# Experts' lists cut into blocks from their end, behind pads of zero rows written in the first stage

## The edit

Each list now starts 256 rows into its room, and those 256 rows are a pad of zeros (with the positions that the scatters skip). Blocks are counted from the end of a list backwards, so that its first block reaches into the pad instead of its last one beyond the end. The pads lie at fixed places, so their writes need no end of a list: SyncE issues four of them (d_xd[0], d_xd[1], d_xs, d_ys) in each of the rounds 6 to 14 of the first stage, 36 in all, with a source that repeats one row of 272 zeros per partition. The writes behind the lists are gone, as many in number. The tables' steps between lists are computed from each list's first row (one small VectorE operation more), and the source of zeros is a tile of its own, filled at the start.

```diff
--- before.py
+++ after.py
@@ -157,7 +157,8 @@
         ones8 = sb("ones8", [P, E])
         tabx = sb("tabx", [P, 2, NBP], I32)
         tabp = sb("tabp", [P, 2, NBP], I32)
-        tail = sb("tail", [P, 2, E], I32)
+        first = sb("first", [P, 2, E])
+        zt = sb("zt", [P, XW])
         ioti = sb("ioti", [P, NBP], I32)
         iotb = sb("iotb", [P, NBP])
         iot2 = sb("iot2", [P, NBP])
@@ -202,6 +203,7 @@
 
         EORDER = list(range(E))
         FIRST_SPLIT = 2 * E + 2
+        FIRST_PAD = 6
 
         s_const = sem("s_const")
         s_vec = sem("s_vec")
@@ -283,11 +285,7 @@
         s_tb = sem("s_tb")
         s_tb0 = sem("s_tb0")
         s_tab = sem("s_tab")
-        s_tail = sem("s_tail")
-        s_tail2 = sem("s_tail2")
-        s_tail3 = sem("s_tail3")
-
-        s_tail4 = sem("s_tail4")
+        s_pad = sem("s_pad")
         s_xb = [sem(f"s_xb{i}") for i in range(NX)]
         s_yo = [sem(f"s_yo{i}") for i in range(NYB)]
         s_yl = [sem(f"s_yl{i}") for i in range(NYB)]
@@ -319,7 +317,7 @@
         NPL = 7
         W_SUM, W_SG, W_CW = range(2, 5)
         NWT = 4
-        NCONST = 16
+        NCONST = 17
 
         NCN = 4
 
@@ -336,7 +334,6 @@
         xb = [t.rearrange("p (j d) -> p j d", j=2) for t in xb]
         sil = [flat(t)[:, i * 2 * D:(i + 1) * 2 * D] for t, i in ((al, 0), (be, 0), (al, 1))]
         hidB, outB = PS[2:5], PS[5:8]
-        zt = ee[:, :, :].rearrange("p a t -> p (a t)")[:, 0:2 * XW].rearrange("p (j d) -> p j d", j=2)
         yb = [flat(t)[:, i * 2 * D:(i + 1) * 2 * D].rearrange("p (j d) -> p j d", j=2)
               for i in range(2) for t in (kk, vv, tr, dl, nx, x1)]
         assert len(xb) == NX and len(yb) == NYB
@@ -392,32 +389,12 @@
                 load_weights(2)
                 load_weights(3)
 
-            def tails():
+            def pads(e):
 
                 sp.wait_ge(s_zt, 2)
-                for s in range(2):
-                    sp.dma_start(d_xd[s][E * CAP:E * CAP + BLK, :].rearrange("(p j) d -> p j d", p=P), zt
-                                 ).then_inc(s_tail, 16)
-                sp.dma_start(d_xs[E * CAP:E * CAP + BLK, :].rearrange("(p j) d -> p j d", p=P), zt[:, :, 0:D]
-                             ).then_inc(s_tail3, 16)
-                sp.dma_start(d_ys[E * CAP:E * CAP + BLK, :].rearrange("(p j) d -> p j d", p=P), zt[:, :, 0:D]
-                             ).then_inc(s_tail4, 16)
-                sp.wait_ge(s_tab, 1)
-                ends = []
-                for e in range(E):
-                    r = sp.value_load(tail[0:1, 0, e:e + 1], min_val=0, max_val=E * CAP - BLK)
-                    sp.dma_start(d_xd[0][bass.ds(r, BLK), :].rearrange("(p j) d -> p j d", p=P), zt).then_inc(s_tail, 16)
-                    ends.append(r)
-                return ends
-
-            def shared_tails(ends):
-                for r in ends:
-                    sp.dma_start(d_xs[bass.ds(r, BLK), :].rearrange("(p j) d -> p j d", p=P), zt[:, :, 0:D]).then_inc(s_tail3, 16)
-
-            def tail_2(e):
-                r = sp.value_load(tail[0:1, 1, e:e + 1], min_val=0, max_val=E * CAP - BLK)
-                sp.dma_start(d_xd[1][bass.ds(r, BLK), :].rearrange("(p j) d -> p j d", p=P), zt).then_inc(s_tail2, 16)
-                sp.dma_start(d_ys[bass.ds(r, BLK), :].rearrange("(p j) d -> p j d", p=P), zt[:, :, 0:D]).then_inc(s_tail4, 16)
+                for rows, width in ((d_xd[0], XW), (d_xd[1], XW), (d_xs, D), (d_ys, D)):
+                    pad = rows[e * CAP:e * CAP + BLK, :].rearrange("(p j) d -> p j d", p=P)
+                    sp.dma_start(pad, zt[:, 0:width].unsqueeze(1).to_broadcast([P, 2, width])).then_inc(s_pad, 16)
 
             sp.wait_ge(s_wl, NP)
             sp.dma_start(x1[:, :, :], x_v[0]).then_inc(s_xr, 16)
@@ -436,14 +413,13 @@
                 if 0 < i - 3 < NCH:
                     sp.wait_ge(s_h2, n(i - 3 - 1, NT, NT))
                     sp.dma_start(x1[:, :, :], x_v[i - 3]).then_inc(s_xr, 16)
-            ends = tails()
-
-            sp.wait_ge(s_tab, 3)
+                if 0 <= i - FIRST_PAD <= E:
+                    pads(i - FIRST_PAD)
+            sp.wait_ge(s_pad, 16 * 4 * (E + 1))
+            sp.wait_ge(s_tab, 2)
             sp.wait_ge(s_sct[0], 16 * NT * NCH)
-            sp.wait_ge(s_tail, 16 * (E + 2))
 
             first_row = {}
-            LATE = 20
 
             def load_block(b):
                 if b >= NX:
@@ -464,26 +440,19 @@
 
             for b in range(NB + LY):
                 if b == NB1:
-                    sp.wait_ge(s_tab, 5)
+                    sp.wait_ge(s_tab, 4)
                     sp.wait_ge(s_sct[1], 16 * NT * NCH)
-                    sp.wait_ge(s_tail2, 16 * E)
                 if b == 10:
                     sp.wait_ge(s_up, n(NCH - 1, 2, 2))
                 if b < NB:
                     load_block(b)
-                if b == LT - 2:
-                    shared_tails(ends)
-                if b >= LATE and (b - LATE) % 4 == 0 and (b - LATE) // 4 < E:
-                    tail_2((b - LATE) // 4)
                 due = [b - LY] if LY <= b < NB + LY and (b - LY) % NB1 >= LT - LY else []
                 if b % NB1 == LT and b < NB:
                     due = list(range(b - LT, b - LY + 1))
                 for w in due:
                     if w == 0:
                         sp.wait_ge(s_scy, 16 * NT * NCH)
-                        sp.wait_ge(s_tail3, 16 * (E + 1))
                     if w == NB1:
-                        sp.wait_ge(s_tail4, 16 * (E + 1))
                         for k in range(NB1 - NYB, NB1):
                             sp.wait_ge(*landed(k))
                     load_result(w)
@@ -514,11 +483,15 @@
                 last = g.memset(iota8[:, e:e + 1], float(e))
             last.then_inc(s_const, 1)
             for e in range(E):
-                last = g.memset(iotac[:, e:e + 1], float(e * CAP))
+                last = g.memset(iotac[:, e:e + 1], float(e * CAP + BLK))
             last.then_inc(s_const, 1)
             for e in range(E):
-                last = g.memset(tb[:, :, e:e + 1], float(e * CAP))
+                last = g.memset(tb[:, :, e:e + 1], float(e * CAP + BLK))
             last.then_inc(s_const, 1)
+            g.memset(wstep[:, :, E - 1:E], float(E * CAP)).then_inc(s_const, 1)
+            g.memset(zt[:, :], 0.0).then_inc(s_zt, 1)
+            pool.wait_ge(s_zt, 1)
+            g.memset(zt[:, C_POS:C_TOK + 1], SKIP).then_inc(s_zt, 1)
             pool.wait_ge(s_const, NCONST)
 
             def norm_scale(w, c, mvw, nm):
@@ -596,11 +569,6 @@
                 if on(i - 6):
                     shared_scatter(i - 6)
 
-            pool.wait_ge(s_rkh, NCH)
-            pool.wait_ge(s_rkl, NCH)
-            g.memset(zt, 0.0).then_inc(s_zt, 1)
-            pool.wait_ge(s_zt, 1)
-            g.memset(zt[:, :, C_POS:C_TOK + 1], SKIP).then_inc(s_zt, 1)
             scale_o(NCH - 1)
             scale_h2(NCH - 1)
             shared_scatter(NCH - 3)
@@ -927,7 +895,7 @@
             shared_out(y)
             shared_high(z)
             shared_out(z)
-            act.wait_ge(s_tab, 3)
+            act.wait_ge(s_tab, 2)
 
             def last_squares(v):
                 w, q, k = NB1 + v, v // 2, v % 2
@@ -951,7 +919,7 @@
             for t in range(NB + 4):
                 if t < NB:
                     if t == NB1:
-                        act.wait_ge(s_tab, 5)
+                        act.wait_ge(s_tab, 4)
                     act.wait_ge(s_Tx, t + 1)
                     if t >= 2:
                         act.wait_ge(s_hid, t - 1)
@@ -1287,7 +1255,6 @@
             def counted():
 
                 dve.wait_ge(s_pl, NCH * NPL)
-                V.tensor_copy(tail[:, :, :], tb[:, :, :]).then_inc(s_tab, 1)
                 V.tensor_tensor(cnt[:, :, :], tb[:, :, :], iotac[:, :].unsqueeze(1).to_broadcast([P, 2, E]), ALU.subtract).then_inc(s_tb, 1)
 
             for i in range(NCH + 2):
@@ -1370,29 +1337,32 @@
 
             def ends_of(h):
                 V.tensor_tensor_scan(cum[:, h, :], ones8[:, :], nbk[:, h, :], zero[:, 0:1], ALU.mult, ALU.add).then_inc(s_tb, 1)
-                V.tensor_scalar(wstep[:, h, :], nbk[:, h, :], -float(BLK), float(CAP), ALU.mult, ALU.add).then_inc(s_tb, 1)
+                V.scalar_tensor_tensor(out=first[:, h, :], in0=nbk[:, h, :], scalar=-float(BLK), in1=tb[:, h, :],
+                                       op0=ALU.mult, op1=ALU.add).then_inc(s_tb, 1)
                 dve.wait_ge(s_tb, n(h, NTB, 5))
                 V.tensor_tensor(big[h], iotb[:, :].unsqueeze(2).to_broadcast([P, NBP, E]),
                                 cum[:, h, :].unsqueeze(1).to_broadcast([P, NBP, E]), ALU.is_ge).then_inc(s_tb, 1)
-                dve.wait_ge(s_tb, n(h, NTB, 6))
+                V.tensor_tensor(wstep[:, h, 0:E - 1], first[:, h, 1:E], tb[:, h, 0:E - 1], ALU.subtract).then_inc(s_tb, 1)
+                dve.wait_ge(s_tb, n(h, NTB, 7))
 
             def experts_of(h):
```

(21 more changed lines are left out.)

## The computation

```python
x = x + layernorm(rwkv(layernorm(x)))            # x: (8, 2048, 256)
xf = layernorm(x).reshape(-1, 256)               # 16384 tokens
topw, topi = top_k(softmax(xf @ router_w), 2)    # 8 experts
combine = zeros.at[rows, topi].add(topw)
h = silu(einsum('nd,edf->nef', xf, w1))
routed = einsum('ne,ned->nd', combine, einsum('nef,efd->ned', h, w2))
shared = sigmoid(xf @ shared_gate_w) * (silu(gate) * up @ shared_down)
x = x + layernorm(routed + shared)
```

## Where the time went without the edit

| | before |
|---|---|
| time, median of 3 | 1617.3 us (1615.18 to 1617.86) |
| span of the profiled execution | 1700.2 us |
| PE busy | 1531.9 us (90%) |
| DVE busy | 1387.4 us (82%) |
| ACT busy | 1332.3 us (78%) |
| POOL busy | 1058.5 us (62%) |
| DMA queue of plain transfers (q1) | 126.13 MB, 25.2% of 16 engines |
| DMA queue of scatters (q0) | 86.04 MB, 13.9% |
| mean granted TensorE clock | 0.972 |

### Profiler output for the unedited kernel

The page is one execution under the profiler, slowest core; times in us unless marked ns, Lnnn a source line. Parts: engine busy times, 40 slices in busy tenths (PEclk is TensorE's granted clock), DMA queues, the critical chain, the costliest instruction groups (busy, mean ns, idle before and its releaser), DMA issues.

```text
span 1700.2 us, 35246 instructions
## 1 busy us (share of the span) xinstructions
PE 1531.9 (90%) x9960; PEld 1367.7 (80%) x9960; DVE 1387.4 (82%) x3139; ACT 1332.3 (78%) x2768; POOL 1058.5 (62%) x1167
## 2 busy tenths in 40 slices
PE   4889999999999999999999996689898888888882
PEld 3778888888888888888888885579898888878782
DVE  4798998999998999999998986467666668888883
ACT  3788988988988998998988986456565568888883
POOL 1156677667667677676676666635564536666665
PEclk8999999999999999999999997889999989999997
DMA  4113223223223223223223212587786645666661
GB/s 118 38 52 101 90 77 114 90 77 114 80 75 101 78 78 101 79 77 101 81 75 101 68 66 98 199 257 244 240 268 201 198 138 157 191 187 199 196 196 43
DMA packets 122316, 214.42 MB, mean 126 GB/s; under 512 B 19975, under 2 KB 62730, under 8 KB 122128
## 3 DMA queue, kind: packets, MB, share of 16 engines
q1 hardware_dynamic: 90064, 126.13, 25.2%
q0 software_dynamic: 32064, 86.04, 13.9%
HBM read 116.37 MB, written 99.39 MB: 127 GB/s over the span
## 4 chain that ended last, share of the span: by engine, by line
PE 63%; issue 8%; DVE 8%; ACT 6%; another core or an unknown queue 4%; POOL 3%; SPq 1%; DMA 1%; DVEq 1%; ACTq 1%; POOLq 0%
PE PS L1483 44%; PE PS L1701 6%; PE PS L1717 5%; PE PS L1475 3%; PE PS L1682 3%; POOL d_xd L575 2%; PE PS L1547 2%; PE PS L1545 1%; ACT al L966 1%; ACT h2h L970 1%; DVE rkl L1455 1%; POOL out L639 1%; DVE rkl L1453 1%; ACTq L959 1%
## 5 line engine op out<-in xcount | busy, mean ns | idle before, releaser
L575 POOL DMA_INDIRECT d_xd<-h2n,ixs x248 | 310.7, 1253 | 201.4 <-DVE h2n L1210 133.9
L1483 PE MATMUL PS<-hTh,wqh 128*128 128x512 f32 x768 | 306.4, 399 | 15.2 <-ACT kk L676 10.0
L1483 PE MATMUL PS<-hTh,wql 128*128 128x512 f32 x768 | 305.9, 398 | 0.0
L1483 PE MATMUL PS<-hTl,wqh 128*128 128x512 f32 x768 | 305.8, 398 | 0.0
L1483 PEld LDWEIGHTS PS<-hTh,wqh 128*128 128x128 f32 x768 | 146.4, 191 | 49.9 <-ACT kk L676 10.9
L1483 PEld LDWEIGHTS PS<-hTh,wql 128*128 128x128 f32 x768 | 145.9, 190 | 34.5
L1483 PEld LDWEIGHTS PS<-hTl,wqh 128*128 128x128 f32 x768 | 146.4, 191 | 33.4
L582 POOL DMA_INDIRECT d_xs<-ysh,ixs x124 | 132.3, 1067 | 46.1 <-issue 46.1
L1701 PE MATMUL PS<-rkh 128*128 128x256 f32 x284 | 86.3, 304 | 56.1 <-DVE rkl L1455 36.8
L1461 DVE TENSOR_TENSOR h2l<-al,h2h 128x512 fp32r<-128x512 f32 x95 | 65.5, 690 | 69.4 <-ACT h2h L970 49.0
L1717 PE MATMUL PS<-weh,h2h 128*128 x380 | 107.7, 283 | 0.7 <-issue 0.6
(11 more groups left out here) (327 smaller groups left out, 5701.2 us busy)
## 6 DMA issues: line engine op xcount, KB each, us to landing
xin<-in_L_attn_x SPq DMA_DIRECT2D x32, 512.0 KB
x<-in_L_attn_x SPq DMA_DIRECT2D x32, 512.0 KB
wqh<-d_xd SPq DMA_DIRECT2D x60, 272.0 KB
wql<-d_xd SPq DMA_DIRECT2D x60, 272.0 KB
d_xd<-ee SPq DMA_DIRECT2D x18, 272.0 KB
wel<-in_L_ffn_w SPq DMA_DIRECT2D x16, 256.0 KB
d_xd<-h2n,ixs POOLq DMA_INDIRECT x248
kk<-d_xs SPq DMA_DIRECT2D x12, 256.0 KB
```

Source lines behind the costliest of these rows:

```text
L575: g.indirect_dma_start(d_xd[s], bass.IndirectOffsetOnAxis(ap=ixs[:, m % 2, k:k + 1], axis=0), h2n_of(m)[:, j, :], None).then_inc(s_sct[s], 16)
L1483: ins = mm_(out_ap, l, r, start=(k == 0), stop=(k == len(todo) - 1))
```

## Measured

About level: a run takes 0.27% less time than it did.

| | before | after |
|---|---|---|
| time, median of 20 | 1618.04 us (1615.18 to 1619.64) | 1613.29 us (1609.33 to 1622.79) |
| ratio, 95% interval | 1 | 0.9973 (0.9964 to 0.9982) |

The change makes the kernel 4.75 us faster by the medians, 0.27%. The forecast was 9 us.

What follows compares the result with a forecast made beforehand. The prediction took the order of transfers, not one engine, as the bound where the change acts. Its terms 7 + 1 + 2 - 1 = 9 us off 1617.3 gave a forecast of 1608.5 us, from 1599 to 1616.

Steps and rivals of the forecast that it cites:

- 7 us for eight writes of zeros ahead of the first load of shared results: Between the stages: SyncE's eight writes delay that load from near 1103.6 to 1111.05 us; removing them gains some 7 us.
- 1 us for eight writes ahead of the block loads: Between the stages: writes for the lists of inputs take their place beside scatters still landing; removing them gains 1 us.
- 2 us for 16 writes amid the blocks: First half of the second stage's blocks: writes slow TensorE from 3.5 to 3.9 us a block; 2 us counted as gain.
- 1 us against the change for 36 new writes in the first stage: First stage, TensorE at 9 tenths: the added writes lengthen a transfer now and then, costing 1 us.
- the forecast had estimated 3 us: Between the stages: a shared scatter needs 3 us to land after its instruction ends, before the load can go out.
- forecast slowdown of 18 us: First stage: 36 writes hold up loads of x or instructions, 0.5 us each, giving 1625 us; chance of slower 0.07.

## Review

### Why the prediction was right in direction and twice too large

The change took 4.75 us off 1618.04 us (ratio 0.9973, 0.9964 to 0.9982). The forecast was 9 us less, made of 7 us for eight writes of zeros ahead of the first load of shared results, 1 us for eight writes ahead of the block loads, 2 us for 16 writes amid the blocks, and 1 us against the change for 36 new writes in the first stage. (1617.3 less 9 is 1608.3; the forecast has 1608.5.)

**The main cause of the gain.** SyncE issues all plain loads in program order, and between the stages it had two sets of eight writes of zeros to issue among them. The table takes the changed kernel and puts writes back or adds some. The last two columns come from one trace of each kernel and count from VectorE's last router reduction, the end of the first stage's routing.

| kernel | time, us | first sum of a block, us | end of the span, us |
|---|---|---|---|
| changed | 1613.29 | 34.0 | 539.9 |
| the set ahead of the block loads back | 1613.24 | 32.8 | 539.0 |
| the set ahead of the load of shared results back | 1612.13 | 34.6 | 540.1 |
| the 16 writes amid the blocks back | 1612.53 | 33.3 | 539.1 |
| 36 more writes in the first stage | 1613.23 | 34.0 | 539.7 |
| both sets between the stages back | 1615.75 | 39.1 | 545.6 |
| all 32 writes back | 1617.62 | 38.7 | 543.8 |
| the set ahead of the load of shared results back, and eight more writes with it | 1622.44 | 42.7 | 548.1 |
| the kernel before | 1618.04 | 38.4 | 543.0 |

So the two sets together cost what the change gained, or most of it, and either of them alone costs nothing. The reason is a slack. In the changed kernel SyncE stands 6.9 us until the last scatter of shared results has landed, ahead of the first load of those results. The set ahead of the block loads used 3.1 us of it (its wait falls to 3.8 us), the other all but 0.2 us, and both together go beyond it. With sixteen writes in the one place, the second eight took 9.05 us of SyncE and brought the first sum 8.1 us later than eight did.

**The step that failed: 7 us for the writes ahead of the first load of shared results.** The mechanism was right, and even the advance of the load was nearly right: it went out 6.2 us sooner (34.7 against 28.5 us after the router reduction), 1.6 us after the instruction of the last shared scatter ended, where the forecast had estimated 3 us. But that advance was taken for the gain. What can be won is about the time for which somebody waits for the load, and the profile showed that time: 2.42 us of VectorE in the first trace, 4.26 us in the clean one. Once the load comes earlier than that, the first sum is held by the block's own work: in the changed kernel it has no wait ahead of it, and it comes 4.4 us sooner, not 6.2. At the end of the span 3.2 us of this are left.

**The second part of that step: the 7 us and the 1 us were added.** The two sets stood for one term of 4.4 us, not for two. With the rest of the change in place either set alone was free. So by these runs it is enough that one of the two is taken out, and taking out the second adds nothing.

**2 us for the 16 writes amid the blocks: not there.** With them back at their places the kernel took 1612.53 us, and TensorE was busy 50.00 of 50.00 us and 100.00 of 100.00 us in the stretches that hold them. The 2 us rested on a stretch of 179 matmuls in 25 us (1175 to 1200 us), held against 200 in the 25 us ahead of it, "before the first of these writes told". But in that trace two of the eight pairs of writes fall into the stretch with 200 matmuls and one into the stretch with 179 (the first write of each pair):

```profile
1156.88 0.35 SPq L419 DMA_DIRECT2D d_xd<-ee  x1
...
1171.43 0.00 SPq L419 DMA_DIRECT2D d_xd<-ee  x1
...
1187.23 0.35 SPq L419 DMA_DIRECT2D d_xd<-ee  x1
```

So the two stretches never were one without and one with these writes. And the slow stretch was a feature of that one profile: in a second trace of the same kernel TensorE does 429 matmuls from 1150 to 1200 us, in the changed one 431.

**1 us against the change for the pads in the first stage: not there either.** TensorE was busy 899.11 us of the 900 us from 100 to 1000 before, 899.05 us after. With twice as many such writes the kernel took 1613.23 us. That the forecast missed by no more is in part luck: this term and the 2 us were both wrong, with opposite signs.

**The forecast slowdown of 18 us** by writes that hold up loads of x or of instructions in a stage without slack did not show in any run, with 36 or with 72 writes.

**What the first trace could have told.** Its span was 1700.2 us where the kernel takes 1617.3. The first stage was whole in it (TensorE busy 899 of 900 us too), the second stretched. A register move of SyncE ahead of one of the eight writes took 0.71 us in it and at most 0.04 us in the clean trace, and the eight writes took 10.40 us in it and 7.52 us in the clean one. So its durations and stalls in that stretch were too long, and the span beside the time gave warning of it before the forecast was made.

**What stays open.** By the medians, all writes back give 1617.62 us with the kernel before at 1618.49 us beside it (ratio 0.9985, interval 0.997 to 1.0), and both sets between the stages back give 1615.75 us, 2.5 us above the changed kernel and 2.6 us below the kernel before beside it. A part of that is TensorE's clock, which differs between executions (last section). Among executions with the same mean granted clock of 0.974 the changed kernel has a median of 1613.58 us (eleven), the one with all writes back 1617.68 us (five) and the kernel before 1619.10 us (ten): 4.1 of 5.5 us are back. At 0.976 both sets back give 1615.36 us (six) and the kernel before 1617.21 us (fifteen). Both comparisons leave 1.4 to 1.9 us that the places of the writes don't explain. Behind the router reduction the traces have nothing left to explain: with either way of putting both sets back the rest of the span takes at least as long as in the kernel before (543.8 and 545.6 against 543.0 us). So if such a share is real, it lies ahead of that point. There the clean trace of the kernel before has the router reduction at 1072.96 us and five traces of the other kernels, whose clock was at the lower level for a part of that stretch too, have it from 1071.66 to 1072.80 us, too close for single traces. The new division with its tables, the source of zeros filled at the start and the four writes behind the last list were not tried apart.

### What to carry to other kernels

Ask of a transfer that you bring forward who waits for it and how long: the gain is about that wait, however much earlier it is issued (here 4.4 us against a wait of 4.26 us), and what takes over is the next bound. Costs ahead of a common wait don't add: one delay fills the slack for free and the next is paid, so undoing one part alone can show nothing where the parts together are most of the gain; try them together before a theory is dropped. And where the profiled span is 5% over the time, get a second profile before any stall in it goes into a sum.

### What the runs showed of the hardware

**A write of zeros held the issuing engine longer where the DMA engines were full; most loads of the same size were not held.** In the first stage of the changed kernel a write of 256 KB took SyncE 0.65 us to issue (from 222.6 to 225.4 us, where four pads go out, the DMA engines were 0.48 busy). In the run with sixteen writes between the stages the same kind of write took 0.99 us in the first eight (7.89 us) and 1.13 us in the second (9.05 us). The rows give the least, the median and the most in ns, of the changed kernel and of that run:

```profile
L397 SPq DMA_DIRECT2D d_xs<-zt x9: 642/652/666, 160.4 to 414.8; - x9
...
L460 SPq DMA_DIRECT2D more<-zt x8: 626/1168/1297, 1099.5 to 1108.0; - x8
```

In the windows of that run which hold its two sets of eight, the DMA engines were full (share before the GB/s):

```profile
1091.60:1099.50 7.90, 5.27 (x29) 5.06 (x29) 2.39 (x4) 3.65 (x8) 6.01 (x7) 0.72 1.03 360
1099.50:1108.60 9.10, 8.27 (x64) 7.86 (x64) 4.13 (x7) 6.52 (x12) 3.84 (x4) 0.94 0.98 330
```

They were as full in the changed kernel from 1103 to 1110 us, and of the eight loads of 256 and 272 KB that SyncE issued there, seven took 0.33 or 0.34 us and one 0.81 us:

```profile
1103.00:1110.00 7.00, 7.00 (x62) 7.00 (x61) 5.28 (x12) 4.98 (x10) 3.38 (x3) 1.00 1.04 373
...
1105.95 0.34 SPq L438 DMA_DIRECT2D kk<-d_xs  x1
```

These loads go out one or two at a time and the writes eight in a row; whether that or the direction makes the difference isn't shown. Either way a train of writes holds every load behind it in program order. The Trainium skill, "DMA: Bandwidth & Descriptors", section "Issuing engines are not separate DMA queues", says that all transfers end on the same 16 DMA engines and that initiating them on several engines only saves the sequencer's time, "which is usually small relative to the DMA itself". For a single write the trace of that run agrees: the writes to the shared results took a median of 1.04 us to issue, and writes of this kind 4.9 us to land. But landings overlap and issues of one engine don't: the second eight took 9.05 us of SyncE and brought the first sum 8.1 us later. Whether another issuing engine would have saved that was not tried.

**TensorE's clock differs after one wait, and the last router reduction comes up to some 4 us sooner or later with it.** All kernels have one wait of TensorE of 14.9 us that begins at about 1033 us. In the changed kernel the clock is then at the lower level:

```profile
1040.00:1050.00 10.00, 2.07 (x10) 2.10 (x11) 7.61 (x8) 5.24 (x7) 8.67 (x10) 0.50 0.13 43
```

What is granted after that differs between executions. The window from 1060 to 1070 us of the kernel before has

```profile
1060.00:1070.00 10.00, 10.00 (x51) 8.22 (x51) 4.08 (x30) 5.64 (x14) 5.96 (x10) 0.66 0.15 52
```

and that of the kernel with both sets of writes back between the stages

```profile
1060.00:1070.00 10.00, 7.92 (x57) 6.72 (x55) 6.11 (x45) 7.47 (x14) 7.71 (x11) 1.00 0.24 86
```

At 0.66 a part of the stretch ran at the lower of the two levels (1.2 instead of 2.4 GHz), at 1.00 all of it at the upper, and the last router reduction came at 1072.96 and at 1067.95 us. The Trainium skill, "TensorE: Matmul & The Clock Gate", section "What's actually happening", names these two levels and says that the clock is set by how busy TensorE has been recently; the rows agree, with 0.50 after the wait as the lowest value. The changed kernel, whose code there is the same as the latter's, has 0.72 in that window and the reduction at 1071.85 us, 3.9 us later. One and the same kernel scatters too: of the changed kernel's executions the eleven with a mean clock of 0.974 have a median of 1613.58 us, the two with 0.977 took 1610.97 and 1611.22 us. Not all of the scatter is the clock: two executions of that kernel took 1620.87 and 1622.79 us at 0.973 and 0.975. So differences of 1 us between these kernels can't be read from few executions. Counted from the router reduction, traces scatter less but still some: in the four traces in which the first sum waits for no load it came after 32.8 to 34.0 us.
